# Latent attention and experts on eight cores: a fourth x buffer, the key-and-value down weight in four column blocks, weights laid out by partition

**Profile.** One profiled execution on the slowest core, in us unless ns is written; L12 is line 12 of the kernel. 1 busy time (PEld: TensorE's weight loads), 2 busy tenths in 40 slices (PEclk: granted clock), 3 DMA queues, 4 the chain that ended last, 5 costly groups with the idle time before them and its releaser, 6 DMA issues.

```text
span 1609.8 us, 30131 instructions; the slowest of 8 cores (1589.4 to 1609.8 us)
## 1 busy us (share of the span) xinstructions
PE 1395.3 (87%) x9725; PEld 811.5 (50%) x9725; DVE 515.5 (32%) x1051; ACT 602.0 (37%) x848; POOL 232.8 (14%) x346
## 2 busy tenths in 40 slices
PE   1888876998899988999799899999999999977782
PEld 1444222455556655444334597777777764433331
DVE  5673599711111111455220132111111110131224
ACT  4554765087889985223200142111111112211120
POOL 2000000000000000000040100000000004464563
PEclk9999899999999999999899999999999999999896
DMA  9978999489999999545869899899999999999987
GB/s 231 221 168 98 115 108 111 59 92 116 109 106 184 163 128 110 165 157 153 166 153 208 172 165 202 168 185 197 183 196 187 238 303 306 287 292 301 273 259 234
DMA packets 61114, 292.40 MB, mean 182 GB/s; under 512 B 12080, under 2 KB 16176, under 8 KB 41520
## 3 DMA queue, kind: packets, MB, share of 16 engines
q0 software_dynamic: 39088, 182.39, 69.0%
q1 hardware_dynamic: 18576, 96.48, 18.7%
q10 hardware_dynamic: 3312, 11.61, 2.0%
HBM read 376.82 MB, written 97.55 MB: 295 GB/s over the span
## 4 chain that ended last, share of the span: by engine, by line
PE 66%; DMA 14%; issue 7%; DVE 6%; ACT 3%; POOL 2%; DVEq 0%; another core or an unknown queue 0%; ACTq 0%; SPq 0%; POOLq 0%
PE PS L1287 22%; PE PS L1121 8%; PE PS L1237 7%; PE PS L1141 7%; PE PS L1171 7%; DMA eo<-eo_st,eid 4%; PE PS L1034 4%; PE PS L1083 4%; DMA ring<-w_bf 3%; DMA g<-eo 2%; DMA out<-bt 2%; DMA ring<-wgu 2%; DMA x_in<-x_full 1%; ACT A_T L674 1%; PE PS L1298 1%
## 5 line engine op out<-in xcount | busy, mean ns | idle before, releaser
L1287 PE MATMUL PS<-ring,hTs 128*128 x2944 | 368.1, 271 | 7.2 <-DMA ring<-wgu 2.1
L1287 PEld LDWEIGHTS PS<-ring,hTs 128*128 128x128 bf16 x2944 | 281.7, 96 | 84.0 <-issue 22.3
L674 ACT ACTIVATE A_T<-PS,ebias 128x1024 bf16<-128x1024 f32 x256 | 263.9, 1113 | 79.7 <-PE PS L1121 78.6
L1141 PE MATMUL PS<-V,A_T 128*128 128x129 bf16 x2048 | 165.6, 224 | 20.5 <-issue 20.1
L1141 PEld LDWEIGHTS PS<-V,A_T 128*128 128x128 bf16 x2048 | 139.3, 100 | 85.4 <-issue 35.3
L1287 PE MATMUL PS<-ring,a_sp 128*128 x644 | 157.2, 385 | 17.7 <-DMA ring<-w_bf 16.8
L731 ACT ACTIVATE sg<-PS 128x128 f32<-128x128 f32 x184 | 51.1, 278 | 314.7 <-PE PS L1287 314.6
L1121 PE MATMUL PS<-q,K 128*128 128x512 bf16 x512 | 157.0, 388 | 10.2 <-issue 5.3
L991 DVE TENSOR_TENSOR at<-sg,PS 128x128 bf16<-128x128 f32 x184 | 53.0, 288 | 320.6 <-ACT sg L731 319.0
L745 ACT ACTIVATE eo_st<-PS 128x512 f32<-128x512 f32 x92 | 54.7, 597 | 203.9 <-DMA eo<-eo_st,eid 144.2
L1237 PE MATMUL PS<-hT,ring 128*128 128x512 bf16 x512 | 117.6, 392 | 4.5 <-issue 3.7
(11 more groups left out here) (197 smaller groups left out, 1293.8 us busy)
## 6 DMA issues: line engine op xcount, KB each, us to landing
ring<-wgu POOLq DMA_DIRECT2D x52, 1024.0 KB, 19.2
ring<-w_bf SPq DMA_DIRECT2D x44, 1024.0 KB, 20.0
w_bf<-wdn POOLq DMA_DIRECT2D x32, 1024.0 KB, 28.5
x_in<-x_full SPq DMA_DIRECT2D x16, 1024.0 KB, 10.6
g<-eo POOLq DMA_DIRECT2D x64, 256.0 KB
w_bf<-wgu POOLq DMA_DIRECT2D x12, 1024.0 KB, 28.1
x_t<-x_full SPq DMA_DIRECT2D x8, 1024.0 KB, 6.0
WoT<-woT POOLq DMA_DIRECT2D x1, 8192.0 KB, 62.4
```

The costliest lines, as they stand in the source:

```text
L674: e.activation(self.A_T[:, third], self.PS[:, half], AF.Exp, bias=self.ebias[:, 0:1], scale=SCL).then_inc(self.exp_out, 1)
L1141: ins = e.matmul(self.PS[:, o0:o0 + 129], self.A_T[:, a0:a0 + P], V[:, v0:v0 + 129], start=False, stop=(kc == 15 and qc % 2 == 1))
L1287: ins = e.matmul(out, stat, self.ring_bytes[:, bass.ds(at + first, 2 * width)].bitcast(BF16), **flags)
```

**Timings so far.**

| | before |
|---|---|
| measured time, median of 3 | 1603.41 us |
| the profiled execution's own time | 1611.45 us |
| its span on the slowest core (core 3) | 1609.8 us |
| spans of the cores | 1589.4 to 1609.8 us |
| TensorE matmul busy | 1395.3 us (87%) |
| ScalarE busy | 602.0 us (37%) |
| VectorE busy | 515.5 us (32%) |
| GpSimd's DMA queue, share of 16 engines | 69.0% |
| SyncE's DMA queue, share of 16 engines | 18.7% |

**Reference program.**

```python
x = x + attn(layernorm(x))
x = x + ffn(layernorm(x))

def attn(h):                       # 16 heads of 128
    q_lat, kv_lat = h @ Wq_down.T + bq_down, h @ Wkv_down.T + bkv_down   # 2048 -> 512
    q_half, k_half = q_lat @ Wq_up.T + bq_up, kv_lat @ Wk_up.T + bk_up   # 512 -> 1024
    v = kv_lat @ Wv_up.T + bv_up                                         # 512 -> 2048
    q, k = concat(q_half, rotary(q_half)), concat(k_half, rotary(k_half))
    return softmax(q @ k.T / sqrt(128)) @ v @ Wo.T + bo

def ffn(x):                        # 8 experts, 2 for each token, and a shared one
    h = rmsnorm(x) * rms_weight
    w = normalized top-2 of softmax(h @ router_w)
    return sum(w[e] * (silu(h @ w_gate[e]) * (h @ w_up[e])) @ w_down[e]) + shared(h)
```

**Change tried.**

`x_in` gets a fourth buffer, at an offset of its own, so the first four tiles are asked for at the start and tile i waits for the normalization of tile i - 4. The down weights are stored by column block (the 128 columns of one projection), and the key-and-value weight is loaded by four transfers of 1 MB float32, each with its own semaphore; the projection m of the first group waits for block m alone. The query down weight and the three up weights are laid out so that each partition's part is one contiguous row; they are still one transfer each. Besides, `bprod_ready`, `bneg_ready` and `ebias_ready` become one counting semaphore, `guard_ready`, and `adr_ready` and `hid_ready` become `list_ready`; each waiter waits for the count that its event has in the vector engine's order.

```diff
         dram("x_full", [S, H]); dram("pos0", [P, 2])
-        dram("wqdT", [H, LAT]); dram("wkvdT", [H, LAT])
-        dram("wqupT", [LAT, QHW]); dram("wkupT", [LAT, QHW]); dram("wvupT", [LAT, H])
+        dram("wqdT", [P, 4 * H]); dram("wkvdT", [4, P, H])
+        dram("wqupT", [P, 4 * QHW]); dram("wkupT", [P, 4 * QHW]); dram("wvupT", [P, 4 * H])
...
-        self.x_in = [sb(f"x_in{i}", H, F32, 49152 + i * 8192) for i in range(3)]
+        self.x_in = [sb(f"x_in{i}", H, F32, 49152 + i * 8192 if i < 3 else 208192) for i in range(4)]
...
-        self.w_in = {n: sem(f"{n}_in") for n in ("w1", "w2", "up", "wo", "rmsw", "router")}
-
-        self.x_in_sem = [sem(f"x_in_sem{i}") for i in range(3)]
+        self.w_in = {n: sem(f"{n}_in") for n in ("w1", "up", "wo", "rmsw", "router")}
+        self.w2_in = [sem(f"w2_in{m}") for m in range(4)]
+
+        self.x_in_sem = [sem(f"x_in_sem{i}") for i in range(4)]
...
@@ -352,11 +352,8 @@
         d = self.d
         own = Chain(e, self.pool_own)
 
-        def weight(w, t, n, width):
-            e.dma_start(out=t[:, :].rearrange("p (k m) -> p k m", m=width),
-                        in_=d[n].rearrange("(k p) m -> p k m", p=P)).then_inc(self.w_in[w], 16)
-
-        weight("w2", self.W2, "wkvdT", LAT)
+        for m in range(4):
+            e.dma_start(out=self.W2[:, m * H:(m + 1) * H], in_=d["wkvdT"][m]).then_inc(self.w2_in[m], 16)
         e.memset(self.c_pi2[:, :], math.pi / 2)
         e.memset(self.c_eps5[:, :], 1e-5)
         e.memset(self.c_eps11[:, :], 1e-11)
@@ -367,7 +364,7 @@
         e.iota(self.ifr[1][:, :], [[1, 1]], base=P, channel_multiplier=1, allow_small_or_imprecise_dtypes=True)
         e.iota(self.rtmp[:, :], [[1, 1024]], base=0, channel_multiplier=0,
                allow_small_or_imprecise_dtypes=True).then_inc(self.const_ready, 1)
-        weight("w1", self.W1, "wqdT", LAT)
+        e.dma_start(out=self.W1[:, :], in_=d["wqdT"][:, :]).then_inc(self.w_in["w1"], 16)
         e.memset(self.ones_bf[:, :], 1.0)
         e.memset(self.ones_f32[:, :], 1.0)
         e.memset(self.onec_bf[:, :], 1.0)
@@ -377,9 +374,9 @@
         e.iota(self.iota8[:, :], [[1, NE]], base=0, channel_multiplier=0, allow_small_or_imprecise_dtypes=True)
         e.iota(self.iota_s[:, :], [[1, NSLOT]], base=0, channel_multiplier=0, allow_small_or_imprecise_dtypes=True)
         e.memset(self.zero[:, :], 0.0).then_inc(self.const_ready, 1)
-        weight("up", self.W3, "wqupT", QHW)
-        weight("up", self.W4, "wkupT", QHW)
-        weight("up", self.W5, "wvupT", H)
+        e.dma_start(out=self.W3[:, :], in_=d["wqupT"][:, :]).then_inc(self.w_in["up"], 16)
+        e.dma_start(out=self.W4[:, :], in_=d["wkupT"][:, :]).then_inc(self.w_in["up"], 16)
+        e.dma_start(out=self.W5[:, :], in_=d["wvupT"][:, :]).then_inc(self.w_in["up"], 16)
         e.dma_start(out=self.router_sb[:, :].rearrange("p (k e) -> p k e", e=NE),
                     in_=d["router"].rearrange("(k p) e -> p k e", p=P)).then_inc(self.w_in["router"], 16)
         e.wait_ge(self.angle_ready, 8)
...
         d = self.d
         for i in range(16):
-            if i >= 3:
-                e.wait_ge(self.xln_ready, i - 2)
-            e.dma_start(out=self.x_in[i % 3][:, :], in_=d["x_full"][i * P:(i + 1) * P, :]).then_inc(self.x_in_sem[i % 3], 16)
+            if i >= 4:
+                e.wait_ge(self.xln_ready, i - 3)
+            e.dma_start(out=self.x_in[i % 4][:, :], in_=d["x_full"][i * P:(i + 1) * P, :]).then_inc(self.x_in_sem[i % 4], 16)
         def x_tile(tc):
...
                 e.wait_ge(self.tr_done, 2 * (i - 3))
-            e.activation(self.x_ln[i % 4][:, :], self.x_in[i % 3][:, :], AF.Identity,
+            e.activation(self.x_ln[i % 4][:, :], self.x_in[i % 4][:, :], AF.Identity,
                          bias=self.nmr[p][:, 0:1], scale=self.rstd[p][:, 0:1]).then_inc(self.xln_ready, 1)
...
-            e.wait_ge(self.x_in_sem[i % 3], 16 * (i // 3 + 1))
+            e.wait_ge(self.x_in_sem[i % 4], 16 * (i // 4 + 1))
             if i >= 2:
                 e.wait_ge(self.xln_ready, i - 1)
             for gi in range(4):
-                own(e.bn_stats(self.stats6[p][:, gi * 6:(gi + 1) * 6], self.x_in[i % 3][:, gi * 512:(gi + 1) * 512]))
+                own(e.bn_stats(self.stats6[p][:, gi * 6:(gi + 1) * 6], self.x_in[i % 4][:, gi * 512:(gi + 1) * 512]))
             own(e.bn_aggr(self.mv[p][:, :], self.stats6[p][:, :].rearrange("p (g x) -> p g x", x=3)))
...
-        e.tensor_scalar(self.adr[:, :], self.es[:, :], float(2 * CHUNK), None, ALU.mult).then_inc(self.adr_ready, 1)
+        e.tensor_scalar(self.adr[:, :], self.es[:, :], float(2 * CHUNK), None, ALU.mult).then_inc(self.list_ready, 1)
...
-                ins = e.matmul(self.bank(4 + s % 4), W[:, k * LAT + mm * P:k * LAT + (mm + 1) * P],
+                ins = e.matmul(self.bank(4 + s % 4), W[:, mm * H + k * P:mm * H + (k + 1) * P],
                                self.xT[g % 2][:, k * 512:(k + 1) * 512], start=(k == 0), stop=(k == 15))
             ins.then_inc(self.lat_done, 1)
 
         for i in range(4):
             turn(i)
-        e.wait_ge(self.w_in["w2"], 16)
         s = 0
         for g in range(4):
             e.wait_ge(self.trd_out, 4 * (g + 1))
             e.wait_ge(self.tra_out, 4 * (g + 1))
             for quarter in range(4):
                 for m in range(quarter * SETS[g] // 4, (quarter + 1) * SETS[g] // 4):
+                    if g == 0 and m < 4:
+                        e.wait_ge(self.w2_in[m], 16)
                     if g == 0 and m == 4:
                         e.wait_ge(self.w_in["w1"], 16)
                     latent(g, m, s)
...
-        "wqdT": np.ascontiguousarray(args["L0_attn_Wq_down"].T),
-        "wkvdT": np.ascontiguousarray(args["L0_attn_Wkv_down"].T),
-        "wqupT": np.ascontiguousarray(args["L0_attn_Wq_up"].T),
-        "wkupT": np.ascontiguousarray(args["L0_attn_Wk_up"].T),
-        "wvupT": np.ascontiguousarray(args["L0_attn_Wv_up"].T),
+        "wqdT": args["L0_attn_Wq_down"].T.reshape(16, P, 4, P).transpose(1, 2, 0, 3).reshape(P, 4 * H),
+        "wkvdT": args["L0_attn_Wkv_down"].T.reshape(16, P, 4, P).transpose(2, 1, 0, 3).reshape(4, P, H),
+        "wqupT": args["L0_attn_Wq_up"].T.reshape(4, P, QHW).transpose(1, 0, 2).reshape(P, 4 * QHW),
+        "wkupT": args["L0_attn_Wk_up"].T.reshape(4, P, QHW).transpose(1, 0, 2).reshape(P, 4 * QHW),
+        "wvupT": args["L0_attn_Wv_up"].T.reshape(4, P, H).transpose(1, 0, 2).reshape(P, 4 * H),
         "woT": np.ascontiguousarray(args["L0_attn_Wo"].T),
         "bqd": np.ascontiguousarray(args["L0_attn_bq_down"].reshape(4, P).T),
         "bkvd": np.ascontiguousarray(args["L0_attn_bkv_down"].reshape(4, P).T),
```

More of the change, by code:

```diff
@@ L284, in semaphores @@
         self.v_done, self.va_out, self.vd_out = sem("v_done"), sem("va_out"), sem("vd_out")
-        self.bprod_ready, self.broot_ready, self.bneg_ready = sem("bprod_ready"), sem("broot_ready"), sem("bneg_ready")
-        self.bbc_done, self.ebias_ready = sem("bbc_done"), sem("ebias_ready")
+        self.guard_ready, self.broot_ready = sem("guard_ready"), sem("broot_ready")
+        self.bbc_done = sem("bbc_done")
         self.sc_done, self.exp_out, self.pv_done, self.ao_out = (
@@ L298, in semaphores @@
         self.mask_ready, self.rank_done, self.rank_out = sem("mask_ready"), sem("rank_done"), sem("rank_out")
-        self.adr_ready = sem("adr_ready")
         self.dl_ready, self.we_ready = sem("dl_ready"), sem("we_ready")
@@ L304, in semaphores @@
         self.slot_tr, self.slot_dve, self.slot_act = sem("slot_tr"), sem("slot_dve"), sem("slot_act")
-        self.hid_ready = sem("hid_ready")
+        self.list_ready = sem("list_ready")
         self.hts_sem = [sem(f"hts_sem{i}") for i in range(6)]
@@ L447, in sparse @@
             chunk(j % RING, d["wgu"][j // NE, j % NE])
-        e.wait_ge(self.hid_ready, 1)
+        e.wait_ge(self.list_ready, 2)
         e.wait_ge(self.o_done, 32)
@@ L493, in gpsimd_program @@
         shared_down(0)
-        e.wait_ge(self.hid_ready, 2)
+        e.wait_ge(self.list_ready, 3)
         for h in range(4 * NSLOT):
@@ L663, in scalar_program @@
                 v_out(2 * u + 1)
-        e.wait_ge(self.bprod_ready, 1)
+        e.wait_ge(self.guard_ready, 1)
         own(e.activation(self.brow[0:1, 0:1], self.brow[0:1, 0:1], AF.Ln))
         e.activation(self.brow[0:1, 0:1], self.brow[0:1, 0:1], AF.Exp, scale=0.5).then_inc(self.broot_ready, 1)
-        e.wait_ge(self.ebias_ready, 1)
+        e.wait_ge(self.guard_ready, 3)
         for g in range(256):
@@ L828, in vector_program @@
         own(e.tensor_reduce(self.brow[0:1, 1:2], self.nrow[0:1, 2:6], AX.X, ALU.max))
-        e.tensor_mul(self.brow[0:1, 0:1], self.brow[0:1, 0:1], self.brow[0:1, 1:2]).then_inc(self.bprod_ready, 1)
+        e.tensor_mul(self.brow[0:1, 0:1], self.brow[0:1, 0:1], self.brow[0:1, 1:2]).then_inc(self.guard_ready, 1)
         e.wait_ge(self.w_in["up"], 16 * 5)
@@ L839, in vector_program @@
```

(12 more changed lines are left out.)

**Forecast.** It took the arrival of x tiles through full DMA engines to bound the first 165 us, the only part changed; the rest shifts as a block: 1603.4 - 2.2 + 0.5 = 1601.7 us, range 1595 to 1608.

**Outcome.** The kernel now needs 1.2% more time.

The changed kernel is slower: the ratio of its time to that of the kernel before is 1.0122, with a 95% interval of 1.0081 to 1.0162, which at 1602.7 us (the median of before, with one run more than above) is 19.6 us (13.0 to 26.0). Its median of four runs, 1625.8 us (1619.96 to 1707.44), contains one execution of 1707.44 us in which the four cores of one die had a lower clock; the ratio leaves it out.

A forecast was written before the change was run, and what follows sets the result against it.

The forecast's parts named there:

- x comes at a rate, 5.6 us a tile, so tile 4 would be in at 30.0 us: Loading of x at the start: with DMA engines full and four buffers, tile 4 lands 2.2 us earlier.
- The way to slower that I named: Weight rows four times longer take x's engine share: 7 us a tile, tile 4 4.8 us late, 1608 us; chance 0.25.
- The first projection starts 12.5 us behind tile 4: Start of the down projections: tile 4's statistics begin at 32.16 us, the first projection at 44.65 us, 12.5 us later.
- The column blocks are needed for the gain: First down projection: blocks let it start with a quarter of the weight, needed for the 2.2 us gain to count.
- The query weight takes back 0.5 us: Behind the first projection: the query down weight, already 2.0 us late, is wanted 2.2 us earlier; 0.5 us is lost.

**Why the prediction was wrong.**

I forecast 1601.7 us, a small gain; the kernel became 19.6 us slower (1.0122 of before). Tiles are the 16 pieces of x of 128 tokens, counted from 0; the first projection is the first matmul with a down weight, and its start is the mean of the 8 cores where nothing else is said.

**The main cause** is the length of the weights' rows. In the traces of this case the DMA engines took packets in turn from the queues that had work, whatever the packets' size. Beside x's rows of 8 KB the weight queue and the x queue passed 144 and 147 packets in 15 us of the changed kernel, 165 and 163 where all down weights had rows of 32 KB, 407 and 407 where they had rows of 8 KB, and 333 and 328 with rows of 2 KB. Where x had little in flight the weights passed more (533 to 38 in 4 us of the kernel before). The Trainium skill's page "DMA: Bandwidth & Descriptors", section "Queues, rings and completion order", states this rule: an engine goes round its queues and changes only at the end of a packet. The traces agree, with those counts. Laying the weights out by partition made a packet of the query down weight 16 times longer. One now held an engine for 1.49 us, where a packet of 2 KB rows had held it for 0.12 us. With the tiny last packets of each transfer counted in, the weight queue took 1.24 us a turn and x 0.40 us, so x got 24.3% of the engines while that weight passed, and tile 5 came 16.2 us after tile 4. The first projection moved from 44.6 to 58.1 us, and the start of attention by 14.3 us. With the down weights in rows of 8 KB and the up weights' rows as before, and the fourth buffer and the four column blocks kept, the kernel took 1.0004 of the time before; with the long rows put alone into the kernel before, the first projection started at 82.8 us and the lowest time was 1643.0 us.

**"x comes at a rate, 5.6 us a tile, so tile 4 would be in at 30.0 us": wrong in the sum.** I took x's rate of before, though the change makes the weight rows longer, which sets that rate. The tiles took 5.9 to 7.2 us beside rows of 8 KB, and tile 4 came at 32.98 us, 0.8 us later than before instead of 2.2 us earlier. Nor was 5.6 us a rate of the engines alone: it held the gaps in which three buffers kept x back. With the fourth buffer put alone into the kernel before, the statistics of tile 4 began at 27.83 us and those of tile 6 at 36.35 us, 4.7 us a tile from the first.

**The way to slower that I named was the one that happened; its size was the mis-sized term.** I had worked out that with queues served packet by packet, rows four times longer would take share from x: 7 us a tile, tile 4 late by 4.8 us, 1608 us in the end. For the key-and-value blocks, whose rows grew from 2 KB to 8 KB, the mechanism holds and the size was too large: 6.5 us a tile and 0.8 us late, for the first tile was in (7.07 us) before the weights took much. The query weight's rows grew from 2 KB to 32 KB, which the diff shows and the sum left out; tile 5, whose statistics began at 49.14 us, began them at 39.70 us when those rows were 8 KB. And I gave this way a quarter of the chances, when packet counts by queue were there to decide it: the totals of the kernel before to 44 us, 2474 of the weights to 1018 of x, hide the turns, but from 10 to 16 us, with both queues at work, 175 and 162 show them.

**"The first projection starts 12.5 us behind tile 4": wrong in what it waits for.** ScalarE's program order ties the first projection to tile 5: it came 8.2 us behind the start of that tile's statistics in both kernels. Before, tile 5 was in already and its statistics began 4.3 us after those of tile 4, as soon as the vector engine was free, which makes the 12.5 us. In the changed kernel they began 16.2 us after, when tile 5 had landed, so tile 5 alone set the start. This is where the loss of 13.5 us arises; the path by tile 4 gave 0.8 us of it.

**"The column blocks are needed for the gain": right, and no gain came of them here.** With short rows put back they let the projection start at 38.9 us, 5.7 us earlier than before (53.2 us with the fourth buffer and no blocks), but x had taken the engines from the next weight, the query down weight; TensorE stood 16.0 us for it, and the kernel took 1.0047 of the time before.

**"The query weight takes back 0.5 us": it took nothing, for another reason.** Its long rows brought it in at 49.2 us instead of 64.4 us, and TensorE, itself late, never waited for it.

**The fourth buffer is not harmless either.** Alone, it made the kernel 1.0029 of before: x was in early and the projection waited 21.3 us for the key-and-value weight. How much it adds beside the long rows was not tried apart.

**What stays open:** 14.3 us are seen at the start of attention, and the measured loss is 19.6 us with an interval from 13.0 to 26.0, which contains 14.3. The profiled executions show no further loss behind attention, rather less: the means of the cores are 12.2 us apart when the experts' first matmul starts (912.1 and 924.3 us) and 6.5 us at the end (1602.5 and 1609.0 us), but that execution of before was 8 us above its median. Whether the other 5 us are real was not settled. Nor were the query weight's rows and the up weights' rows put back one by one; that the query weight's did the harm is read from the trace, in which nothing else passed the weight queue from 34 to 46 us.

**What to carry to other kernels.**

When two queues kept the DMA engines full here, the length of a packet decided who got them: the engine time of longer rows, for a transfer that was not urgent, came out of the one that was. Before changing a layout or a number of buffers in such a stage, count packets and time share of each queue in stretches where both have work, for a whole stage's totals mix in the gaps. Then work out the engine time for a packet, and recompute every arrival on the path, that of later tiles included. More transfers in flight on one queue are not free: here three x buffers with 2 KB weight rows, and four with 8 KB rows, took the same time (1.0004), and the other pairs that were tried cost time (four with 2 KB, three with 32 KB).

**What the hardware showed that I had not expected.**

- While the queues had work their turns were even to within a few packets (at the least even, 162 to 175), also for a queue of tiny transfers: 407, 407 and 407 packets in 18 us for x, weights and the bias tables, of 8 KB, 8 KB (both float32, as read) and some 20 bytes on average.
- Each transfer passes one tiny packet more on each of the 16 engines: 16 tiles of x of 128 rows are 2304 packets, 144 for a tile. By an estimate from the counts it costs its queue a full turn: 9 turns of 1.72 us come to 15.5 of the 16 us that a tile took beside rows of 32 KB, 8 turns only to 13.8.
- A row of 32 KB in float32 went as one packet and held its engine for 1.49 us (102 of them in 12 us of the changed kernel). The section "Queues, rings and completion order" of the Trainium skill's page "DMA: Bandwidth & Descriptors" says that a packet typically holds some 9 to 17 descriptors; the traces here count one packet for each row, besides the tiny one, and show no descriptors.
- Longer rows made the weights only a quarter cheaper. A megabyte of weights (as written in bf16) took 0.429 x 16 x 44 / 2.52 = 120 us of engine time in rows of 2 KB and 0.746 x 16 x 15 / 1.97 = 91 us mostly in rows of 32 KB. What it saved did not help here: the query down weight was in 25 us before its first use.
